# Group attention of a decoder layer: the loop over groups written out, jobs in other slots, and the key blocks normalised on ScalarE

## The diff under test

The loop over groups is written out: all eight groups are code in sequence, and counts that came from registers become constants. B0 and B1 move from slots 4 and 5 to 6 and 7; Y0 to Y3 from 8-11 to 9-12; T4 stays in 12, T0 in 13, T1 and T2 share 14, T3 is alone in 15. The banks of the jobs are given by a table. The second output is copied in slot 15 instead of 14, and the roundings and quantisations move by one to five slots, so that the second kind's fall into the next step. The second weight split of half b=1 goes from slot 0 to 1. `deviations` and `apply` go from slot 7 to 8; GpSimd's `apply` keeps the 16 query blocks, and the four key blocks are normalised by ScalarE in slot 11 (`apply_keys`), with a semaphore of their own for T4. VectorE takes the Y projections ahead of the low part in its slot.

```diff
-SLOT_JOBS = {0: ("A0",), 1: ("A1",), 2: ("A2",), 3: ("A3",), 4: ("B0",), 5: ("B1",), 8: ("Y0",), 9: ("Y1",),
-             10: ("Y2",), 11: ("Y3",), 12: ("T4",), 13: ("T0",), 14: ("T1",), 15: ("T2", "T3")}
-APPLY_ORDER = [4 * BT + t for t in range(BT)] + list(range(4 * BT))
-OUTPUT_AT = {10: 0, 14: 1, 2: 2, 6: 3}
-ROUND_AT = {11: 0, 15: 1, 3: 2, 6: 3}
-QUANTISED_AT = {13: (0, 0), 0: (1, 1), 4: (2, 1), 7: (3, 1)}
+BANK_OF = dict(A0=1, A1=0, A2=1, A3=0, B0=1, B1=0, Y0=1, Y1=0, Y2=1, Y3=0, T4=1, T0=1, T1=0, T2=1, T3=0)
+
+SLOT_JOBS = {0: ("A0",), 1: ("A1",), 2: ("A2",), 3: ("A3",), 6: ("B0",), 7: ("B1",), 9: ("Y0",), 10: ("Y1",),
+             11: ("Y2",), 12: ("Y3", "T4"), 13: ("T0",), 14: ("T1", "T2"), 15: ("T3",)}
+ACT_APPLIES = range(4 * BT, 5 * BT)
+POOL_APPLIES = range(4 * BT)
+OUTPUT_AT = {10: (0, 0), 15: (1, 0), 2: (2, 1), 6: (3, 1)}
+ROUND_AT = {14: (0, 0), 0: (1, 1), 5: (2, 1), 7: (3, 1)}
+QUANTISED_AT = {15: (0, 0), 1: (1, 1), 6: (2, 1), 8: (3, 1)}
...
     def loop(body):
         def run(eng):
-            body(0, True, False)
-            with eng.Fori(1, GROUPS - 1) as g:
-                body(g, False, False)
-            body(GROUPS - 1, False, True)
+            for g in range(GROUPS):
+                body(g, g == 0, g == GROUPS - 1)
         return run
...
-                for i in APPLY_ORDER:
+                for i in POOL_APPLIES:
...
-                    if b == 1 and u == 0 and not last_group:
+                    if b == 1 and u == 1 and not last_group:
                         split(2, g + 1, w_base(g) + W1N, next_done, next_count("B1", n), 4 * KT * (g + 1))
...
-                    if u == 7 and not last:
+                    if u == 8 and not last:
                         deviations(n + 1)
                         apply(n + 1)
...
+            def apply_keys(m):
+                act.wait_ge(s_shift, m + 1)
+                for i in ACT_APPLIES:
+                    act.activation(norm_block(i), norm_block(i), ACT.Identity, scale=rstd[:, i:i + 1],
+                                   bias=shift[:, i:i + 1]).then_inc(applied_act, 1)
...
+                    if u == 11 and not last:
+                        apply_keys(n + 1)
...
                     if not (first and u == 0):
                         reciprocal(n if u else n - 1, (u - 1) % UX)
+                    for name in SLOT_JOBS.get(u - 1, ()):
+                        if name[0] == "Y" and not first:
+                            project_out(n - 1, int(name[1]), 1 - b)
                     if not (first and u < 2):
                         parts_lo(n if u >= 2 else n - 1, (u - 2) % UX)
...
                 elif k == "T":
-                    pe.wait_ge(applied, BLOCKS * m + BT * (T_ORDER.index(name) + 1))
+                    if j == 4:
+                        pe.wait_ge(applied_act, BT * (m + 1))
+                    else:
+                        pe.wait_ge(applied, len(POOL_APPLIES) * m + BT * (j + 1))
```

More of the change, by code:

```diff
@@ L1166, in y_count, with job_bank, same_bank_before @@
     return BT * n + t + 1
[L1169 to L1177, removed]
+def job_bank(name, m):
+    if m == 0:
+        return NEXT.index(name) % 2
+    if m == GROUPS * B + 1:
+        return int(name[1]) % 2
+    return BANK_OF[name]
+def same_bank_before(name, m, now, before):
+    k = job_bank(name, m)
+    mine = [j for j in now[:now.index(name)] if job_bank(j, m) == k]
     if mine:
         return mine[-1], True
-    mine = [j for j in before if job_bank(j) == job_bank(name)]
+    mine = [j for j in before if job_bank(j, m - 1) == k]
     return (mine[-1], False) if mine else (None, False)
@@ L1237, in group_attention @@
     next_done, next_read, y_done, y_added = (sem(f"x_{x}") for x in ("next_done", "next_read", "y_done", "y_added"))
-    s_stats, s_chain, s_shift, applied = (sem(f"x_{x}") for x in ("stats", "chain", "shift", "applied"))
+    s_stats, s_chain, s_shift, applied, applied_act = (
+        sem(f"x_{x}") for x in ("stats", "chain", "shift", "applied", "applied_act"))
     t_lo, v_lo = sem("x_t_lo"), sem("x_v_lo")
@@ L1273, in group_attention, with job_values @@
     value_scale = cols[:, C_SCALAR + SC_V:C_SCALAR + SC_V + 1]
-    def job_values(name):
-        return JOB[job_bank(name)].rearrange("p (t s c) -> p t s c", t=2, s=2)
+    def job_values(name, m):
+        return JOB[job_bank(name, m)].rearrange("p (t s c) -> p t s c", t=2, s=2)
     with nc.Block() as block:
@@ L1410, in read_job @@
             def read_job(name, m, b):
-                k, j, J = name[0], int(name[1]), JOB[job_bank(name)]
+                k, j, J = name[0], int(name[1]), JOB[job_bank(name, m)]
                 act.wait_ge(next_done, next_count(name, m))
@@ L1418, in read_job @@
                 elif k == "B":
-                    Jv = job_values(name)
+                    Jv = job_values(name, m)
                     act.activation(qr[:, 2 * j:2 * j + 2, 4 * DH:5 * DH], Jv[:, :, 0, :], ACT.Copy,
@@ L1460, in _ @@
             for name in NEXT:
+                if name == "T4":
+                    apply_keys(0)
                 read_job(name, 0, 0)
@@ L1467, in step @@
                         parts_hi(n if u else n - 1, (u - 1) % UX)
-                    if u in OUTPUT_AT and not (first and u < LAG + 2):
-                        if OUTPUT_AT[u] == 0 and b == 0:
+                    if u in OUTPUT_AT and not (first and OUTPUT_AT[u][1]):
+                        kind, late = OUTPUT_AT[u]
+                        if kind == 0 and b == 0:
                             act.wait_ge(s_rsm, g + 1)
-                        output(n if u >= LAG + 2 else n - 1, OUTPUT_AT[u])
+                        output(n - late, kind)
+                    if u == 11 and not last:
+                        apply_keys(n + 1)
                     for name in SLOT_JOBS.get(u, ()):
@@ L1499, in value_lo @@
                 dve.wait_ge(next_read, next_count(name, m))
-                dve.scalar_tensor_tensor(out=l, in0=job_values(name)[:, :, 1, :], scalar=value_scale, in1=h,
+                dve.scalar_tensor_tensor(out=l, in0=job_values(name, m)[:, :, 1, :], scalar=value_scale, in1=h,
                                          op0=ALU.mult, op1=ALU.subtract).then_inc(v_lo, 1)
@@ L1515, in project_out @@
                 x = X[:, BT * b + t, :]
-                dve.scalar_tensor_tensor(out=x, in0=JOB[job_bank(f"Y{t}")], scalar=psc[:], in1=x, op0=ALU.mult,
+                dve.scalar_tensor_tensor(out=x, in0=JOB[job_bank(f"Y{t}", n + 2)], scalar=psc[:], in1=x, op0=ALU.mult,
                                          op1=ALU.add).then_inc(y_added, 1)
@@ L1569, in step @@
                     for name in SLOT_JOBS.get(u - 1, ()):
-                        if name[0] == "Y" and not first:
-                            project_out(n - 1, int(name[1]), 1 - b)
                         if name in V_ORDER and not last:
@@ L1575, in step @@
                             block_stats(name, n + 1)
-                    if u in ROUND_AT and not (first and u < LAG + 2):
-                        output_round(n if u >= LAG + 2 else n - 1, ROUND_AT[u])
+                    if u in ROUND_AT and not (first and ROUND_AT[u][1]):
+                        kind, late = ROUND_AT[u]
+                        output_round(n - late, kind)
                     if u == 7 and b == 0:
@@ L1590, in _ @@
             parts_lo(STEPS - 1, UX - 1)
-            output_round(STEPS - 1, 2)
-            output_round(STEPS - 1, 3)
+            for kind in range(1, KINDS):
+                output_round(STEPS - 1, kind)
             for t in range(BT):
@@ L1609, in run_job @@
             def run_job(name, m, b, now, before):
-                k, j, J = name[0], int(name[1]), JOB[job_bank(name)]
-                held, here = same_bank_before(name, now, before)
+                k, j, J = name[0], int(name[1]), JOB[job_bank(name, m)]
+                held, here = same_bank_before(name, m, now, before)
                 if held:
```

## What the kernel has to compute

```python
B, S, SC, H, NH, G, D = 2, 512, 1024, 512, 16, 8, 128      # SC: rows of the context
ln_out = _ln(hidden, ln_w, ln_b)
q  = _ln(fp8_linear(ln_out, wq,  q_in_scale),  qln_w,  qln_b)    # 8 groups x 2 heads x 128
qx = _ln(fp8_linear(ln_out, wqx, qx_in_scale), qxln_w, qxln_b)   # the same, for the context
k  = _ln(fp8_linear(ln_out, wk,  k_in_scale),  kln_w,  kln_b)    # 8 groups x 128
v  =     fp8_linear(ln_out, wv,  v_in_scale)
core = gqa(q, k, v)           # softmax(q k / sqrt(128)) v over the 512 own rows
xout = gqa(qx, kx, vx)        # the same over the 1024 context rows
cat  = concatenate([core, xout])
out  = round_fp8(cat / proj_smooth) @ wproj.T * scales
```

## Where the time went without the edit

| | |
|---|---|
| median of 3 runs | 2626.44 us (2618.44 to 2631.51) |
| profiled execution, its own time | 2629.77 us |
| its span, first to last instruction | 2628.0 us |
| busy in the span: PE, DVE, ACT, POOL | 89%, 54%, 43%, 45% |
| group attention, its first exp to the last Y job | about 577 to 1595 us |
| experts | about 1606 us to the end |

### One profiled run, no edit

One profiled execution on the slowest core, in us unless ns is written; L12 is line 12 of the kernel. 1 busy time (PEld: TensorE's weight loads), 2 busy tenths in 40 slices (PEclk: granted clock), 3 DMA queues, 4 the chain that ended last, 5 costly groups with the idle time before them and its releaser, 6 DMA issues. The chain is left out here.

```text
span 2628.0 us, 42146 instructions
## 1 busy us (share of the span) xinstructions
PE 2340.2 (89%) x14528; PEld 1319.2 (50%) x14528; DVE 1411.5 (54%) x2920; ACT 1124.8 (43%) x2101; POOL 1170.1 (45%) x1476
## 2 busy tenths in 40 slices
PE   6899898868897979787979875999999999999999
PEld 4566444445565656555656643444444444444444
DVE  5766785338886868677868885121323122222221
ACT  3455474446675757665757762121121211111110
POOL 3422246658775757565757532313131222223131
PEclk9799699969998989898989997999999999999999
DMA  3000012226777777777767774010101020101000
GB/s 143 33 26 10 17 65 113 97 68 137 154 144 132 138 141 131 126 128 132 140 138 130 145 133 165 32 65 32 64 32 64 32 96 26 69 32 64 0 0 32
DMA packets 421584, 225.03 MB, mean 86 GB/s; under 512 B 404400, under 2 KB 404912, under 8 KB 413232
## 3 DMA queue, kind: packets, MB, share of 16 engines
q1 hardware_dynamic: 415952, 186.74, 31.9%
q10 hardware_dynamic: 5472, 36.18, 4.3%
HBM read 103.34 MB, written 18.87 MB: 47 GB/s over the span
## 5 line engine op out<-in xcount | busy, mean ns | idle before, releaser
L1787 POOL TENSOR_SCALAR hh<-h 128x512 f16<-128x512 f32 x128 | 104.8, 819 | 679.0 <-DVE h L1885 679.0
L1814 ACT ACTIVATE sil<-bank 128x512 f32<-128x512 f32 x128 | 76.4, 597 | 772.4 <-PE bank L299 772.4
L1885 DVE TENSOR_TENSOR h<-bank,sil 128x512 f32<-128x512 f32 x128 | 88.6, 692 | 530.6 <-PE bank L299 423.1
L1522 DVE TENSOR_REDUCE xnm<-bank 128x1 f32<-128x512 f32 (+1 forms) x256 | 243.7, 952 | 196.2 <-PE bank L299 196.1
L1439 ACT ACTIVATE xprob<-bank,xnm 128x1024 f32<-128x1024 f32 (+1 forms) x240 | 221.1, 921 | 231.9 <-DVE xnm L1522 231.8
L1534 DVE SCALAR_TENSOR_TENSOR xparts<-xprob,xri,xparts 128x1024 f16<-128x1024 f32 (+1 forms) x240 | 275.4, 1148 | 6.1 <-ACT xparts L1447 6.1
L1447 ACT ACTIVATE xparts<-xprob,xri 128x1024 f16<-128x1024 f32 (+1 forms) x240 | 227.4, 947 | 10.7 <-DMA xpt<-xparts 10.1
L297 PE MATMUL bank<-eXTh,ewh_gate 128*128 128x512 f16 x512 | 194.8, 380 | 4.3 <-DVE ewl_gate L1832 4.3
L298 PE MATMUL bank<-eXTh,ewl_gate 128*128 128x512 f16 x512 | 194.7, 380 | 0.0
L299 PE MATMUL bank<-eXTl,ewh_gate 128*128 128x512 f16 x512 | 194.6, 380 | 0.0
L297 PE MATMUL bank<-eXTh,ewh_up 128*128 128x512 f16 x512 | 194.1, 379 | 0.2 <-DVE ewl_up L1832 0.2
(11 more groups left out here) (263 smaller groups left out, 6021.7 us busy)
## 6 DMA issues: line engine op xcount, KB each, us to landing
xkv<-kv_made ACTq DMA_DIRECT2D x16, 1024.0 KB, 6.9
raw_gate<-in_gate SPq DMA_DIRECT2D x8, 2048.0 KB, 7.8
raw_up<-in_up SPq DMA_DIRECT2D x8, 2048.0 KB, 8.2
raw_down<-in_down SPq DMA_DIRECT2D x8, 2048.0 KB, 8.1
xwraw<-in_w_group ACTq DMA_DIRECT2D x15, 1024.0 KB, 5.5
kv_made<-vst SPq DMA_DIRECT2D x16, 512.0 KB, 4.3
kv_made<-kst SPq DMA_DIRECT2D x16, 512.0 KB, 2.6
kvraw<-in_w_kvx SPq DMA_DIRECT2D x4, 1024.0 KB, 6.6
```

The lines of the kernel that those rows point to most:

```text
L1522: dve.tensor_reduce(nm[:, s:s + 1], SC[u % 2][:, 0:L], AX.X, ALU.max, negate=True).then_inc(maxed, 1)
L1787: pool.tensor_scalar(hh[half][:, f, :], h[i % 2][:], 1.0, 1.0, ALU.mult, ALU.mult).then_inc(h_hi, 1)
L1814: act.activation(sil[i % 2][:], bank[:, 2 * (i % 2), :], ACT.Silu, scale=1.0 / WS).then_inc(silu, 1)
L1885: dve.tensor_tensor(h[i % 2][:], bank[:, 2 * (i % 2) + 1, :], sil[i % 2][:], ALU.mult).then_inc(made, 1)
```

## Forecast, written ahead of the run

TensorE bounds the kernel, and only its pauses in group attention can give time. Savings of 31.2 (b=1), 29.0 (b=0), 3.1 (n=14), 2.2 (before step 0) and 45.8 (jumps) total 111.3: 2629.77 to 2518.5, median 2515 us; range 2480 to 2570.

## Timing with the edit

The edit saved 4.8% of the run time.

The changed kernel takes 2500.41 us (median of 4 runs, 2494.96 to 2501.78) against 2627.46 for the kernel before on the same chip: a ratio of 0.9517, 95% interval 0.9488 to 0.9546, that is 127 us less. Its profiled execution took 2499.1 us (span 2497.3). The forecast was 2515.

The account below looks back on a forecast made before the run.

Parts of the forecast that it names:

- The loop: Group loop, groups 1 to 6: writing it out removes five jumps back, with TensorE's idle waits and low clock, 45.8 us.
- the 3.59 us: Group loop: a half-group step after a jump runs 3.59 us longer, because granted clock is 0.85 over its first 12 us.
- the 9.15 a jump: Group loop: each jump back costs 5.56 us in the step it ends plus 3.59 in the next, together 9.15.
- Y0: TensorE's wait before the first Y job for the rounded output: 4.27 shrinks to 2.3 us (b=0), 1.74 to 0.5 (b=1).
- T jobs: Late slots of each step: new banks and order cut TensorE's waits at T0, T3, A0 from 4.8 to 1.6 us.
- Steps: Group attention, 16 slots each: b=1 falls from 58.25 to 53.8 us, b=0 from 62.43 to 57.6, n=14 from 58.13 to 55.0.
- Keys on ScalarE: Slot 11: four key blocks cost ScalarE 1.5 us a step, unseen by TensorE; GpSimd's 2.2 less gains 2.2 before step 0.
- Transposes: Slot 12: products of units 6 and 7 wait for transposes beside slot 8's loads, 2.0 us in b=0, 1.2 in n=14.
- The total: Whole kernel: 111.3 us less, 2518.5 for the profiled execution and 2515 for the median, own range 2498 to 2535.
- the stray wait: Group attention: a single 6.99 us TensorE wait for a transpose at 1127.79, assumed to remain.

## Looking back

### Why the prediction was right, and where not

**The loop.** Right: 45.8 worked out, 43.6 measured alone; the waits are gone in the run with the loop written out, and with TensorE alone written out no wait put down to "issue" in the group attention is longer than 0.9 us. One reading in it was wrong: the 3.59 us that n=12 is longer than n=2 were put down to the granted clock, but 12 us at 0.85 cost 1.8. The steps were cut at the first exp, and after a jump that cut falls earlier in TensorE's work: n=12 holds 415 matmuls against 398 in n=2, n=3 381 against 399 in n=13. What n=12 has too much, n=3 has too little, so the 9.15 a jump stands. But it isn't one price. In the new order the loop costs 67 with all engines looping, in longer waits at the jump, at `cat`, and in low clock. Among the runs with a loop, the collision of transposes with the loads of slot 0 enters only where TensorE doesn't jump and the other engines do: there collisions are 25 of 40. The Trainium skill, "Advanced Engine Details and Errata", Control Flow Timing, gives about 108 ns for a compare-and-branch; the rows show 0.6 to 1.9 us on VectorE and 6.8 to 8.6 on TensorE. The Trainium skill's "Runtime: NRT & Kernel Launch", Instruction fetch mechanics, says that a taken branch outside the fetched window stalls for a fetch; the rows agree in kind, but no run here varied the length of the loop.

**Y0.** b=1: 0.5 forecast, 0.85 to 0.92 measured; b=0: 2.3 forecast, 1.65 to 2.71 measured in five of the six steps and 0.75 in n=10, where a transpose had held TensorE for 2.1 us before. The chain (split, `cat`, rounding, `cat`) is as the prediction has it. Not seen: GpSimd is idle 6.5 to 9.9 us ahead of it.

**T jobs.** 1.6 forecast; 0.7 measured in b=1, 0.7 to 1.8 in b=0. The term was too large.

**Steps.** b=1: 53.8 forecast, 54.08 measured on average; b=0: 57.6 and 57.24; n=14: 55.0 and 52.65, since of the waits put there for Y0, T jobs and transposes (3.3 in all) only 0.9 came, at the T jobs. TensorE's busy time, taken as 51.7, is 52.1 to 52.2; that and the 0.36 more for Y0 made up in b=1 for what the T jobs didn't take, so part of how well the steps fit is luck.

**Keys on ScalarE.** "TensorE doesn't see them" holds for ScalarE's side: 1.9 us a step where 1.5 were taken, and no wait for `shift`. What failed is GpSimd's side: its 2.2 us less were counted only for 2.2 us ahead of step 0. Taking the move back costs 76, of which 61 go when the loads are moved away. The Trainium skill, "SBUF — State Buffer", Who interferes with whom, has VectorE, in its modes that use two ports, and GpSimd contend for a shared pair of ports that one of them holds for a whole instruction while the other waits. The trace agrees: 2.79 us is the 0.28 of the operation and some 2.5 in which GpSimd's last apply (to 672.59) and its two operations of 1.15 and 1.16 run without a pause. Which mode VectorE was in, no run shows.

**Transposes.** The size was near and the place wrong, so that this term fits is luck. 2.0 us a step were put in slot 12 (units 6 and 7); there the wait is at most 0.63 in steps 1 to 14. The waits are in half b=0, for transposes of the step before beside the loads of slot 0: in slot 4 (units 14 and 15) in five steps, in slot 2 (units 12 and 13) in n=6, where unit 13's own transpose goes out beside the loads. They are 0.5 to 3.2 us, 8.1 in the six steps, 1.4 on average. The prediction had looked only at the loads of slot 8.

**The total.** The median of 2500.41 is at the lower end of the forecast's own range (2498 to 2535). 2518.5 was the forecast for the profiled execution, 2499.1 came. Of the 19.4 us between, 7.0 are the stray wait that I left in, 7.5 lie ahead of the group stage in code that isn't changed (its first projection starts at 533.45 instead of 540.94), 2.1 are n=0, 2.4 n=14 and 1.4 the tail after n=15 begins; the rest goes 1.0 the other way. The 7.5 vary from execution to execution: the same projection starts at 528 to 542 us in the traces of these kernels. The first two are no gain of the change, so of the 130.7 us between the two profiled executions some 116 are its own.

**One thing the sum got right only as a whole.** It adds terms. Undone singly, loop, keys, banks and slots cost 67, 76, 61 and 103 us, 307 together (291 by the ratios), where all of them are worth 127. The loop's term is also right for its edit alone, in the old order (43.6). The others were read off whole steps with all moves made, and none of them is the price of its own edit taken back.

### What to carry to other kernels

In an order written out by hand, price the whole new step; here every single edit taken back cost more than its term. List, for each transfer that is late on the path, which other transfers go out within a few us of it, in every slot: a delay of 1 to 2 us on a side engine may push one across. Ahead of removing a wait, look at what is late next on the same step: here the wait for transposes in b=0 had covered a part of Y0's, and when it went, Y0's wait grew.

### What the runs showed of the hardware that was not expected

A transpose that lands after 4.3 to 4.5 us by itself takes 9.1 to 12.9 us when it goes out beside loads of 1 MB and 0.5 MB (kernel after, and keys back on GpSimd). The loads themselves land after 9.0 and 10.1 us with the transposes of units 13 and 14 beside them (the views above), instead of 6.3 and 7.4 in the kernel after, where unit 14's alone goes out beside them:

```profile
xwraw<-in_w_group ACTq DMA_DIRECT2D x1, 1024.0 KB, 6.3
xw2raw<-in_w_kv ACTq DMA_DIRECT2D x1, 512.0 KB, 7.4
```

At a loop's jump back TensorE stands 6.8 to 7.1 us in one order and 8.0 to 8.6 in another, and VectorE 0.6 to 0.9 in one run and 0.9 to 1.9 in another.
